# Gate product before root product, rank products before query and key products, index conversion on GpSimd

### What does this kernel compute?

```python
# attention: o is (B, T, H, Dv), g the gate projection
on = o * jax.lax.rsqrt(jnp.mean(o * o, axis=-1, keepdims=True) + EPS) * gnorm_w
o = on * g * jax.nn.sigmoid(g)
x = x + ga * (o.reshape(B, T, H * Dv) @ Wo)
# experts
routing_weights, selected = jax.lax.top_k(router_logits, 2)
```

### What was edited?

The first product of the head outputs uses the gate and not the root, and stands before the clip of the value weights on VectorE; the second uses the root, at the old place. It is the first that `t1_rdy` reports. On PE the rank products move from behind the value projection to ahead of the query and key products. The conversion of the two chosen indices to floats leaves `choose` on VectorE; GpSimd does it in a new function `code`, ahead of the first scatter of each pair, and the one-hot comparison reads the integers. Two semaphores are merged into one (`late_ve_rdy`), which is left out here.

```diff
+            def code(batch):
+                tiles = group_tiles(group_of(batch))
+                need_group(pool, "oh_rdy", batch)
+                nc.gpsimd.tensor_copy(xrow[:, tiles, CODE + 1:CODE + 3], topi[:, tiles, 0:2]).then_inc(S["code_rdy"], 1)
...
 # GpSimd, iteration
                 b = i - 9
                 if live(b):
+                    if b % 2 == 0:
+                        code(b)
+                    need_group(pool, "code_rdy", b)
                     need_group(pool, "slot_rdy", b)
                     scatter(b, 0)
...
 # GpSimd, after the pipeline (b = 12, and b = 14 the same)
             b = 12
+            code(b)
+            need_group(pool, "code_rdy", b)
             need_group(pool, "slot_rdy", b)
             scatter(b, 0)
...
 # VectorE, choose
-                link(nc.vector.tensor_copy(xrow[:, tiles, CODE + 1:CODE + 3], topi[:, tiles, 0:2]))
                 link(nc.vector.tensor_tensor(onehot[:, buf, :, 1:1 + w].rearrange("p e (t k) -> p e t k", k=2),
                                              iota_e[:].unsqueeze(2).unsqueeze(3).broadcast_to([P, NE, n, 2]),
-                                             xrow[:, tiles, CODE + 1:CODE + 3].unsqueeze(1).broadcast_to([P, NE, n, 2]), ALU.is_equal))
+                                             topi[:, tiles, 0:2].unsqueeze(1).broadcast_to([P, NE, n, 2]), ALU.is_equal))
...
 # VectorE, iteration, behind the sums of the exponentials and before the clip of wvT
+                b = i - 6
+                if live(b):
+                    need(dve, "sq_rdy", b)
+                    need(dve, "gate_rdy", b)
+                    nc.vector.tensor_tensor(onT1[:], b7[:, 0:T], gate[:, b % 4, :], ALU.mult).then_inc(S["t1_rdy"], 1)
...
                 b = i - 6
                 if live(b):
+                    need(dve, "t1_rdy", b)
                     need(dve, "rs_rdy", b)
-                    nc.vector.tensor_tensor(onT1[:], b7[:, 0:T], rs[:], ALU.mult).then_inc(S["t1_rdy"], 1)
-
-                b = i - 6
-                if live(b):
-                    need(dve, "t1_rdy", b)
-                    need(dve, "gate_rdy", b)
-                    nc.vector.tensor_tensor(onT[:, b % 2, :], onT1[:], gate[:, b % 4, :], ALU.mult).then_inc(S["on_rdy"], 1)
+                    nc.vector.tensor_tensor(onT[:, b % 2, :], onT1[:], rs[:], ALU.mult).then_inc(S["on_rdy"], 1)
...
 # VectorE, after the pipeline
             b = 15
-            need(dve, "rs_rdy", b)
-            nc.vector.tensor_tensor(onT1[:], b7[:, 0:T], rs[:], ALU.mult).then_inc(S["t1_rdy"], 1)
+            need(dve, "sq_rdy", b)
+            need(dve, "gate_rdy", b)
+            nc.vector.tensor_tensor(onT1[:], b7[:, 0:T], gate[:, b % 4, :], ALU.mult).then_inc(S["t1_rdy"], 1)
             prepare(0)
             need(dve, "t1_rdy", b)
-            need(dve, "gate_rdy", b)
-            nc.vector.tensor_tensor(onT[:, b % 2, :], onT1[:], gate[:, b % 4, :], ALU.mult).then_inc(S["on_rdy"], 1)
+            need(dve, "rs_rdy", b)
+            nc.vector.tensor_tensor(onT[:, b % 2, :], onT1[:], rs[:], ALU.mult).then_inc(S["on_rdy"], 1)
...
 # PE, iteration: moved from behind the value projection to ahead of the query and key products
+                b = i - 8
+                if group_ending(b) is not None:
+                    need_group(pe, "oh_rdy", b)
+                    need(pe, "t1_rdy", b + 2)
+                    rank(group_ending(b))
```

More of the change, by code:

```diff
@@ L192, in build @@
             s_mm s3_copied s_copied s_masked lg_mm lg2_rdy lgtok_tp lgsub_rdy pexp_rdy sum_rdy ssq_rdy pT_tp px_rdy a_first a_mm a_copied a_masked
-            oT_mm sq_rdy ms_mm rsln_rdy rs_rdy t1_rdy on_rdy wob_rdy out_mm x1_rdy mv2_rdy rs2ln_rdy ve2_rdy rs2_rdy xn2_rdy xn2T_tp h2T_rdy h3_mm h3_rdy sq3_rdy rs3ln_rdy ve3_rdy rs3_rdy xrow_rdy
-            set_route pad_fill pad_st endrow_rdy oh_rdy rank_mm slot_rdy xs_early xs_late table_rdy rb_mm rb_rdy dve_chain
+            oT_mm sq_rdy ms_mm rsln_rdy rs_rdy t1_rdy on_rdy wob_rdy out_mm x1_rdy mv2_rdy rs2ln_rdy late_ve_rdy rs2_rdy xn2_rdy xn2T_tp h2T_rdy h3_mm h3_rdy sq3_rdy rs3ln_rdy rs3_rdy xrow_rdy
+            set_route pad_fill pad_st endrow_rdy oh_rdy code_rdy rank_mm slot_rdy xs_early xs_late table_rdy rb_mm rb_rdy dve_chain
             f_ld f_st f_s0 f_s pw_rdy f_fin outb_rdy
@@ L505, in _ @@
             need(pool, "mv2_rdy", b)
-            nc.gpsimd.tensor_scalar(ve2[:], mv2[:, b % 4, :, 1], EPS, None, ALU.add).then_inc(S["ve2_rdy"], 1)
-            pool.wait_ge(S["ve2_rdy"], 1)
+            nc.gpsimd.tensor_scalar(ve2[:], mv2[:, b % 4, :, 1], EPS, None, ALU.add).then_inc(S["late_ve_rdy"], 1)
+            pool.wait_ge(S["late_ve_rdy"], 1)
             nc.gpsimd.tensor_tensor(rs2[:, b % 4], ve2[:], halves[:], ALU.pow).then_inc(S["rs2_rdy"], 1)
@@ L518, in _ @@
             need(pool, "sq3_rdy", b)
-            nc.gpsimd.tensor_scalar(ve3[:], ss3[:, b % 4], 1.0 / D, EPS, ALU.mult, ALU.add).then_inc(S["ve3_rdy"], 1)
-            pool.wait_ge(S["ve3_rdy"], 1)
+            nc.gpsimd.tensor_scalar(ve3[:], ss3[:, b % 4], 1.0 / D, EPS, ALU.mult, ALU.add).then_inc(S["late_ve_rdy"], 1)
+            pool.wait_ge(S["late_ve_rdy"], 2)
             nc.gpsimd.tensor_tensor(rs3[:, b % 4], ve3[:], halves[:], ALU.pow).then_inc(S["rs3_rdy"], 1)
@@ L1452, in iteration @@
                     last.then_inc(S["v_mm"], 1)
[L1454 to L1458, removed]
                 b = i - 5
```

### What does the profiler show before the change?

The page is one execution under the profiler, slowest core; times in us unless marked ns, Lnnn a source line. Parts: engine busy times, 40 slices in busy tenths (PEclk is TensorE's granted clock), DMA queues, the critical chain, the costliest instruction groups (busy, mean ns, idle before and its releaser), DMA issues.

```text
span 473.9 us, 11506 instructions
## 1 busy us (share of the span) xinstructions
PE 407.0 (86%) x3266; PEld 339.5 (72%) x3266; DVE 388.2 (82%) x1111; ACT 315.1 (66%) x829; POOL 323.4 (68%) x372
## 2 busy tenths in 40 slices
PE   3587999988979989899899757699999999999990
PEld 1265777766666667576577534599999999999990
DVE  2669899999999989999989985578777788786485
ACT  1077779877867877787688664675555555555484
POOL 4576766679879969979766545287787567666542
PEclk9999999999999989999999879899999999999997
DMA  6961000000000000000000060236544222227243
GB/s 156 236 174 28 19 16 3 17 7 20 25 7 19 26 13 14 25 12 14 25 13 19 19 202 19 56 92 208 145 116 103 77 76 69 76 71 271 82 154 116
DMA packets 33933, 33.66 MB, mean 71 GB/s; under 512 B 7036, under 2 KB 27680, under 8 KB 33744
## 3 DMA queue, kind: packets, MB, share of 16 engines
q1 hardware_dynamic: 27600, 22.39, 17.3%
q0 software_dynamic: 4320, 9.22, 5.8%
q10 hardware_dynamic: 1952, 1.32, 1.1%
HBM read 20.43 MB, written 12.48 MB: 69 GB/s over the span
## 4 chain that ended last, share of the span: by engine, by line
PE 46%; DVE 40%; ACT 7%; issue 5%; POOL 1%; ACTq 0%; DMA 0%; DVEq 0%; POOLq 0%
PE sa_ps L1592 14%; PE sa_ps L1602 7%; PE bank L1602 7%; DVE rz L1140 3%; DVE z L1130 3%; DVE wkT L894 2%; DVE z L1049 2%; PE bank L1583 2%; DVE mx L1170 2%; DVE z L1066 2%; DVE rot L1092 2%; PE bank L1440 2%; DVE st L885 2%; DVE rot L1093 2%; DVE Px L1100 2%
## 5 line engine op out<-in xcount | busy, mean ns | idle before, releaser
L736 ACT ACTIVATE work<-sa_ps,work 128x128 f32<-128x128 f32 x284 | 81.2, 369 | 55.4 <-PE sa_ps L1592 54.6
L484 POOL DMA_INDIRECT y_dram<-work,idxr x71 | 71.5, 1007 | 37.8 <-DVE idxr L1197 25.2
L390 POOL DMA_INDIRECT xe_dram<-xrow,slot x64 | 72.6, 1135 | 23.2 <-issue 13.2
L1592 PE MATMUL sa_ps<-work 128*128 128x128 f32 x568 | 77.5, 279 | 0.0
L1592 PEld LDWEIGHTS sa_ps<-work 128*128 128x128 f32 x568 | 68.8, 191 | 0.2 <-DVE work L1204 0.2
L1602 PE MATMUL sa_ps<-w2s,work 128*128 x288 | 38.3, 276 | 0.7 <-DVE work L1230 0.7
L1602 PE MATMUL bank<-w2s,work 128*128 x280 | 37.1, 275 | 0.0
L1602 PEld LDWEIGHTS sa_ps<-w2s,work 128*128 128x128 f32 x288 | 35.0, 192 | 0.9 <-issue 0.9
L1602 PEld LDWEIGHTS bank<-w2s,work 128*128 128x128 f32 x280 | 34.1, 192 | 0.0
L1376 PE MATMUL sa_ps<-Px,wvT 64*128 64x128 f32 (+1 forms) x256 | 28.1, 356 | 6.3 <-DVE Px L1100 6.1
L395 POOL TENSOR_SCALAR_AFFINE_SELECT A_sb<-A_sb 128x768 f32<-128x768 f32 (+1 forms) x32 | 19.9, 648 | 19.3 <-ACT A_sb L704 19.2
(11 more groups left out here) (289 smaller groups left out, 1133.1 us busy)
## 6 DMA issues: line engine op xcount, KB each, us to landing
work<-xe_dram SPq DMA_DIRECT2D x71, 69.5 KB
work<-in_w SPq DMA_DIRECT2D x1, 2048.0 KB, 11.0
outf<-outf_dram SPq DMA_DIRECT2D x1, 2048.0 KB
xrow<-y_dram SPq DMA_DIRECT2D x4, 512.0 KB, 5.4
out<-x_sb SPq DMA_DIRECT2D x7, 256.0 KB, 2.3
y_dram<-work,idxr POOLq DMA_INDIRECT x71
modb<-mod_dram SPq DMA_DIRECT2D x16, 64.0 KB, 3.0
xe_dram<-xrow,slot POOLq DMA_INDIRECT x64, 2.5
```

The costliest lines, as they stand in the source:

```text
L390: nc.gpsimd.indirect_dma_start(xe_dram, bass.IndirectOffsetOnAxis(slot[:, 4 * batch + column:4 * batch + column + 1], 0), xrow[:, tile, :] ...
L484: nc.gpsimd.indirect_dma_start(y_dram, bass.IndirectOffsetOnAxis(idxr[:, n % RING["scat"]:n % RING["scat"] + 1], 0), y[:, n % RING["scat"] ...
L736: last = nc.scalar.activation(hid[:, n % 2, c, :], up_bank[n % 2][:, c * P:(c + 1) * P], ACT.Gelu, bias=w1c[:, n % 3, FF + c:FF + c + 1])
L1592: last = mm(up_bank[n % 2][:, c * P:(c + 1) * P], w1c[:, n % 3, c * P:(c + 1) * P], xgT[:, n % 3, :], start=True, stop=True)
```

### What were the times without the change?

| | |
|---|---|
| median of 3 runs | 475.67 us |
| profiled execution, its own time | 475.67 us |
| its span | 473.9 us |
| granted TensorE clock, mean | 0.972 |
| busy: PE, VectorE, ScalarE, GpSimd | 407.0, 388.2, 315.1, 323.4 us |
| chain that ended last | PE 46%, DVE 40%, ACT 7%, issue 5%, POOL 1% |

### Faster or slower?

The edit saved 1.3% of the run time.

The changed kernel takes 472.0 us (median of 6 executions, 468.83 to 473.27) where the kernel before takes 478.52 us beside it (474.92 to 481.21); the ratio is 0.9867 with a 95% interval of 0.9833 to 0.9901, so 4.7 to 8.0 us less. The profiled execution took 468.83 us, with a span of 467.1 us and a mean granted clock of 0.963.

A forecast was written before the change was run, and what follows sets the result against it. In attention the chain of waits was taken to run mostly on VectorE, PE joining once per pair of batches. Terms 2.5 + 3 + 1.5 - 1 = 6 us gave 469.7 us, between 465.0 and 474.2.

The forecast's parts named there:

- The wait for the ranks: Attention, VectorE waiting before placing ranks, 4.0 us over four waits: ranks ready before VectorE asks, 3 us gained.
- The cast: Attention, VectorE's eight casts of chosen indices, some 5 us, leave; half returns as slowing beside GpSimd: 2.5 us gained.
- 1 us for GpSimd: Attention, conversion on GpSimd before each pair's first scatter, about 0.6 us, delays key sum and later masks: 1 us charged.
- The hand-over to the experts: End of attention, VectorE idles 3.57 us for the root; product moved ahead frees first expert tile's preparation: 1.5 us gained.
- The way to a slower kernel: Attention, GpSimd's later masks and normalisation cost seven pairs 1.2 us each: near 478 us; slower by over 0.5%: 0.08.

### Why was the prediction right?

Predicted was 469.7 us from 475.67 us, 6.0 us less; measured is a ratio of 0.9867 in one comparison and 0.9895 in another, 5 to 6.4 us less. The main cause is the order in the attention stage, PE's rank products ahead of its query and key products and the gate product first on VectorE: the changed kernel with only the index conversion put back on VectorE still has a ratio of 0.9882, and its attention ends 5.8 us earlier than before, of 6.85 us for the whole change (one trace each; the attention stages themselves start up to 0.6 us apart). The sum was right, its terms were not: the order brought nearly twice what was counted for it, and that made up for a hand-over that brought nothing and a conversion that brought less than counted. That the two sides cancelled to within a microsecond is luck.

- **The wait for the ranks, forecast at 3 us.** Right in mechanism, too small in size: VectorE's wait for the ranks is gone, and the order as a whole is worth 5.6 to 5.8 us. About half of it is the place of the rank products: with these alone put back behind the value projection, the ratio is 0.9948, attention ends 4.2 us later (296.72 against 292.51 us) and VectorE waits 5.4 us for ranks again. At like clock a pair of batches takes 33.2 to 33.4 us with the ranks behind and 32.3 to 32.6 us with them ahead. The early gate product, to which the forecast gave nothing of its own, ended attention another 1.3 us earlier in the traces with the ranks at the old place; how it does so is not shown.
- **The cast, forecast at 5 us off and half of that back, less 1 us for GpSimd: 1.5 us net.** This step failed in size: not half came back but all of it, in four of the five pairs between 120 and 270 us. There the compare grew by 0.29 us, the scan by 0.31 us and the clip of the key weights by 0.24 us (0.42 to 0.66 us), together the cast's 0.84 us, and the stretch from the reduction ahead to the subtraction behind kept its length (2.58 and 2.56 us). VectorE ends its clip 0.31 to 0.34 us after GpSimd's normalisation with the cast and without it. The forecast had named the clip, which did slow down beside the normalisation, and overlooked the compare and the scan. (The 0.42 us that it read as a clip alone, at 200.12 us, stood beside GpSimd's gate product from 200.20 us on. Over the whole change the nine key clips in that window hardly differ, 8.7 and 8.8 us, because those of the batches between the pairs became shorter, mostly 1.37 instead of 1.68 us.) On top of the order the conversion ended attention 0.9 to 1.1 us earlier, 0.2 to 0.4 us of which lie ahead of the first batch's maximum; in the ratios (0.9882 without it, 0.9867 and 0.9895 with it) it does not show. Moved alone it gave a kernel 0.7% slower, for what happened behind attention. By the Trainium skill, SBUF — State Buffer, section "Who interferes with whom", a VectorE instruction with two inputs in SBUF contends with a GpSimd instruction that reads SBUF; the compare has two such inputs, and its rows agree: 0.74 us beside GpSimd's mask and 0.21 us in the last pair, where GpSimd computes nothing. The scan has two as well and took 0.31 us beside the normalisation before and 0.62 us after; why it differs is not shown. The compare on integers costs what it cost on floats (0.21 against 0.23 us there). GpSimd's conversion takes 0.20 us in most pairs, not 0.6.
- **The hand-over to the experts, forecast at 1.5 us.** This step failed. The first tile's preparation no longer stands behind the root, and the first expert products start 4.56 us after ScalarE's last square instead of 5.69 us. But what follows them needs ScalarE, whose table load still comes about 6 us after that square (6.02 against 5.61 us), behind the root, the router's normalisation and the rows for the experts; the next products start at 8.60 us instead of 8.56. With only the last batch's products in the new order the fifth tile's transpose came 0.1 us later. The wait of 3.57 us that VectorE showed there was idle time of an engine that was not the bottleneck.
- **What the forecast left out.** PE's clock. In three pairs PE had waited 1.93 us for ScalarE's square, the granted clock fell (0.57 over the 4 us from 200 us on, so mostly 1.2 GHz), and VectorE then waited 1.3 us for query and key products, 4.0 us in all; in the two pairs between 80 and 250 us in which the clock stayed up it did not wait for them. Idle-filling products on PE in five pairs kept the clock at 1.00 there, cut that wait to 0.5 us and ended attention 2.5 us earlier; the kernel took 468.62 us where the changed kernel took 472.35 us on the same chip.
- **The way to a slower kernel, GpSimd's work falling on VectorE's clips and scans for about 478 us.** It did occur in kind but was small in attention: the value clip went from 0.42 to 0.72 us, while its scans became shorter (from 785 to 679 ns each, two to a clip). The 478 us do not follow from the forecast's own terms: seven pairs at 1.2 us are 8.4 us, less 3 us for the ranks, which gives 481 us. Where such contention cost most is the combine stage, which the change does not touch: the kernels with only the conversion, or only the last batch's products, took 4.5 and 4.6 us more there than the traced execution of the kernel before, and were 0.7% slower.

How much of the kernel's spread from execution to execution is the combine stage's, the expert tiles' and PE's clock's stays open; one execution of each kernel was traced, and two of the changed one. Those two end attention within 0.2 us of each other and yet differ by 2.7 us in their spans (467.1 and 469.8 us), 2.5 us of it in the expert tiles.

### What carries over to other kernels?

When a wait moves from one product to another and keeps its length, look at what it is made of and compare the end of the stage: here 4.0 us for the ranks (0.41 us in each of two pairs at full clock, 1.5 and 1.7 us in two at half clock) became 4.0 us for the query and key products (1.3 us in each of three pairs at half clock, none at full clock), and attention was still 6.85 us shorter. An instruction that is slow beside GpSimd is not worth its traced length: take it away and those behind it inherit the contention, here all of it, since VectorE came out of the stretch with GpSimd either way. And an idle engine in the trace says nothing of a gain until you have followed the other engines to the same point.

### What did the runs show of the hardware?

- The order of two starts, 0.01 us apart, decides 1.1 us: VectorE's product over 128x4 elements took 1.27 us when GpSimd's addition over 128x512 had started 0.01 us before it, 0.98 us when it began 0.31 us into the addition, and 0.16 us when the addition started 0.05 us after it. With that repeated five times the combine stage has two lengths, 14.3 and 18.9 us from the first such product to the last. The same section of the Trainium skill's page SBUF — State Buffer says that which of the two was issued first, and not the operation's shape, decides who blocks; the rows agree.
- PE's granted clock fell at or shortly after the end of an idle time of some 1.93 us in some pairs and not in others (in the kernel before at 167 and 235 us after 1.95 and 1.94 us idle, but not at 134 and 202 us after 1.94 us; in the changed kernel at 200 us and not at 232 us in one execution, at 231 us and not at 199 us in another, each after 1.93 us). 1.89 us of filler products, 40 added matrix instructions in all, kept it up in all pairs from 100 to 260 us; that kernel was 0.8% shorter than the changed one.
